# Flamingo gated layer on eight cores: without unread products between the stages, all low parts of the later weights on POOL

## The chip, the cores and the metric

The kernel runs on the 8 cores of one Trainium2 chip. Each core takes half of one batch's rows and all of the weights; the cores don't talk to one another. The metric is the device time of one execution in microseconds, that of the slowest core. Of the kernel before there are three runs: 268.2, 267.2 and 267.51 us, median 267.51. The profile is of one execution that took 267.22 us; on its slowest core, core 7, the first and the last instruction are 265.1 us apart.

Engines: TensorE (PE in the rows; PEld is its weight load), VectorE (DVE), ScalarE (ACT), GpSimd (POOL), SyncE (SP), which here only issues DMAs.

## The reference

Per batch: cross-attention of 2048 rows onto 77 context rows with 8 heads, then a gated feed-forward whose three matrices and whose inputs are rounded in blocks of 16 to a grid of 4-bit numbers:

```
x = x + tanh(g_xattn) * xattn(ctx, layernorm(x), mask, b)
x = x + tanh(g_ffn)   * ffn(layernorm(x))

fp4(v):  scale = max(max|v| over 16 / 6, 1e-12);  q = nearest grid value of v / scale, times scale
ffn(y):  gate = fp4(y) @ fp4(w_gate).T ;  up = fp4(y) @ fp4(w_up).T
         h = silu(gate) * up
         return fp4(h) @ fp4(w_down).T
```

x is (4, 2048, 512), w_gate and w_up (1408, 512), w_down (512, 1408). A core has 1024 rows of x, that is 8 tiles t = 0..7 of 128 rows, or 4 pairs p of tiles.

## The kernel before

The 1408 hidden units are cut into six groups g: five of 256 and one of 128. Each group has three pieces of weights (gate, up, down), 18 pieces in all, and `PIECES` says in which order they are made. A cell (p, g) is one pair of tiles with one group; `CELLS` gives the order of the 24 cells. Products are made in two halves: an operand is split into a high part, rounded to the matmul's own type, and a low part, the rest; a product is then hi*hi + hi*lo + lo*hi, three matmuls per 128 inputs. So a gate-up step is 12 matmuls and a down step is 6 (3 for the last group).

All five engines work in order, each through a list of steps written out by hand (`SYNC_STEPS`, `VECTOR_STEPS`, `GPSIMD_STEPS`, `SCALAR_STEPS`, `TENSOR_STEPS`). A step is a name and a number; it waits for its inputs on semaphores, and whatever stands behind it on its engine waits with it. The steps that matter here:

- Attention, numbered by half tiles (two per tile) unless said otherwise: LN and LP (statistics of tile t on VectorE, then on POOL), Q (normalized tile, ScalarE), QT and QC (its transposes on TensorE, their copy on ScalarE), SC (logits, TensorE; SC n also needs Y n-2, as the bank is used again), SM (maxima, VectorE), EX (exponentials, ScalarE), PT and PC (transposes and copy), PV (times the values, TensorE), Y (division and sum into x, VectorE).
- Quantization of a tile of x: Z and XP (statistics), XN, XS (scales), XU (division by them, POOL), XR (codes, ScalarE), XQ (rounding to the grid, VectorE), XG (times the scales, POOL), XT (transposes, TensorE), XH and XL (high and low parts).
- Weights, piece n: WA and WD (loads by SP; WD fills one of three buffers, so WD n waits until piece n-3 is used up), WS (scales, VectorE), WB and WE (the scales go through DRAM and come back spread out), WU (POOL), WR (ScalarE), WQ (VectorE), WG (POOL), WC (high part, ScalarE), WF (low part). Pieces 0 and 1 come through TensorE instead (WT, WH, WL). WF of pieces 2 to 8 is on POOL, of pieces 9 to 17 (`LATE_PIECES`) on VectorE, with a semaphore of its own, `late_split`.
- Feed-forward: GU n (gate and up of tile n % 2 of cell n // 2), SI and HM (silu, product), HS, HU, HR, HQ, HG, HT, HH, HL (the same quantization for h, by cells; the last cells by single tiles), DN (down products), DO (sum into x), OS (store).

`wait_for_weights` (L923 ff.) makes a GU or DN wait until all pieces up to its own are made, by the semaphores that `split_by` (L430) picks. W n in TensorE's list calls `keep_warm` (L931): n matmuls of 256 columns whose result nobody reads (L936). Before the list there are 16 and 20 of them at the head, around the transposes of the keys (L942).

Of the kernel before, what the change touches and what calls it, by code (L numbers as in the profile page):

```python
# [203 lines left out]
VECTOR_STEPS = """
LN0 B0 WS0 LN1 SM0 SM1 WS1 LN2 Y0 Y1 SM2 WQ0 Z0 LN3 SM3 LN4 Y2 WQ1 WS2 SM4 WL0 Y3 XS0 WL1 SM5 Y4 Z1 WS3
SM6 Y5 WL2 XQ0 LN5 SM7 WL3 Z2 XS1 Y6 WQ2 Y7 XQ1 SM8 XL0 SM9 WS4 LN6 Y8 Z3 Y9 SM10 XS2 SM11 WQ3 XL1 XQ2 WS5
Y10 Y11 SM12 Z4 LN7 XS3 SM13 Z5 XL2 XS4 HM0 XQ3 Y12 WS6 HM1 HS0 WQ4 XQ4 HM2 XS5 XL3 HQ0 Y13 HM3 SM14 HS1
Z6 WQ5 XQ5 HM4 XL4 WS7 HM5 HQ1 SM15 HL0 XL5 XS6 HS2 HL1 HM6 WS8 HQ2 HM7 HS3 Y14 XQ6 Y15 Z7 WQ6 HL2 HM8 HQ3
HM9 HS4 XS7 DO0 WS9 XQ7 XL6 HQ4 HL3 HM10 DO1 WQ7 HM11 XL7 HS5 WS10 HQ5 DO2 HM12 HM13 HS6 WQ8 HQ6 HM14 HM15
HS7 HL4 DO3 WS11 HL5 HQ7 WQ9 HM16 WS12 HM17 HS8 WQ10 HL6 HM18 HQ8 WF9 HM19 DO4 HL7 HS9 WF10 WS13 HQ9 DO5  # L210
HM20 HM21 WQ11 HS10 WS14 HL8 HM22 HQ10 HM23 WF11 WQ12 HS11 DO6 WS15 HM24 HQ11 WF12 HM25 WQ13 HS12 HL9 WQ14
HM26 WF13 DO7 HM27 HS13 WS16 HQ12 HL10 HL11 WF14 HM28 HQ13 DO8 HM29 HS14 WQ15 HM30 WS17 HQ14 HM31 HL12
HL13 DO9 HM32 HL14 HM33 HS15 WQ16 WF15 DO10 HQ15 HS16 DO11 HM34 HQ16 HM35 WQ17 HL15 HS17 DO12 HQ17 HM36
WF16 HM37 HS18 DO13 HQ18 HL16 HM38 DO14 HM39 HS19 WF17 HQ19 HL17 HM40 HS20 DO15 HM41 HM42 HL18 HQ20 HL19
HS21 DO16 HQ21 HS22 HM43 HS23 HL20 HQ22 HQ23 DO17 HM44 HS24 DO18 HM45 HS25 HQ24 HL21 DO19 HM46 HM47 HL22
HS26 HQ25 HL23 DO20 HL24 HQ26 DO21 HL25 HL26 DO22 DO23
# [14 lines left out]
PC11 WC3 QC6 SI0 EX12 XN4 XH2 EX13 XR3 PC12 SI1 Q7 PC13 XR4 SI2 WR4 SI3 XN5 QC7 XH3 HR0 WC4 WR5 XR5 XH4
SI4 SI5 HH0 HR1 EX14 XH5 XN6 EX15 HH1 SI6 PC14 SI7 XR6 HR2 PC15 WC5 HH2 WR6 SI8 HR3 SI9 XN7 XH6 XR7 HR4
SI10 HH3 WR7 SI11 WC6 XH7 SI12 SI13 HR5 HH4 WC7 HR6 WR8 SI14 SI15 WR9 HH5 HR7 WC8 HH6 SI16 SI17 WR10 SI18
WC9 HH7 HR8 SI19 WC10 WR11 SI20 SI21 HR9 HH8 WC11 SI22 HR10 SI23 WR12 HH9 WC12 HR11 SI24 SI25 WR13 WR14
# [10 lines left out]
DN0 XT6 DN1 GU11 DN2 HT3 DN3 GU12 XT7 HT4 DN4 GU13 DN5 GU14 DN6 GU15 HT5 GU16 DN7 GU17 HT6 GU18 HT7 GU19  # L245
DN8 GU20 DN9 GU21 DN10 HT8 DN11 GU22 DN12 GU23 HT9 GU24 DN13 GU25 HT10 GU26 DN14 GU27 HT11 GU28 DN15 GU29
DN16 GU30 HT12 DN17 GU31 HT13 DN18 GU32 DN19 GU33 HT14 DN20 GU34 DN21 GU35 DN22 HT15 DN23 GU36 DN24 HT16
DN25 GU37 DN26 GU38 DN27 HT17 GU39 DN28 HT18 DN29 GU40 DN30 GU41 DN31 HT19 GU42 DN32 GU43 DN33 HT20 GU44
# [817 lines left out]
```

## Time and profile before

| what | core 7, the slowest |
|---|---|
| time of the profiled execution | 267.22 us |
| span on the core | 265.1 us |
| TensorE busy | 258.2 us, 97% |
| VectorE busy | 194.8 us, 73% |
| POOL busy | 176.4 us, 67% |
| ScalarE busy | 131.8 us, 50% |
| chain that ended last, TensorE's share | 69% |
| chain that ended last, POOL's share | 12% |

An engine's busy share is a mean over stages with different limits. TensorE's ends are modelled and overlap: a matmul of 512 columns has a row of some 0.39 us, while the next one starts 0.23 us after it. The time that a product takes is therefore read from start to start. A row of the timeline is: start, duration, engine, line, operation, written tile <- read tiles, shapes, how many, and in brackets the idle time of the engine just before it and what ended it.

### The profile page before, as it was taken

To read this page: it belongs to the slowest core of one execution; us is meant where nothing else is said; L and a number is where in the kernel's file an instruction comes from. 1 tells how busy PE (TensorE), PEld (TensorE's weight loads), DVE (VectorE), ACT (ScalarE), POOL (GpSimd) and SP (SyncE) were. 2 spreads that over 40 slices of the span, in tenths; PEclk is the share of its full clock that TensorE was granted. 3 is DMA by queue.
4 is the path that set the end of the run, shared out by engine and by line. 5 is a ranking of instruction groups with operands and counts; after the bars stand their busy time and mean duration, and the time that the engine had idled before them with its cause. 6 is when DMAs were issued, how large, how long until landed. Compare 5 with 4: busy or idle time off the path is not lost.

```text
span 265.1 us, 4467 instructions; the slowest of 8 cores (263.0 to 265.1 us)
## 1 busy us (share of the span) xinstructions
PE 258.2 (97%) x1432; PEld 218.5 (82%) x1432; DVE 194.8 (73%) x486; ACT 131.8 (50%) x271; POOL 176.4 (67%) x176
## 2 busy tenths in 40 slices
...
GB/s 136 271 159 0 145 150 206 85 209 107 195 65 14 87 208 4 194 123 175 76 137 90 240 103 115 159 97 104 4 132 37 4 0 0 0 7 53 61 83 119
DMA packets 15213, 27.52 MB, mean 104 GB/s; under 512 B 6665, under 2 KB 6921, under 8 KB 15190
## 3 DMA queue, kind: packets, MB, share of 16 engines
...
## 4 chain that ended last, share of the span: by engine, by line
PE 69%; POOL 12%; DVE 9%; issue 4%; ACT 2%; DMA 2%; SPq 0%; ACTq 0%
PE gu L1004 10%; PE gu L1002 10%; PE gu L1003 10%; PE tr L923 8%; PE down L1026 5%; PE down L1028 5%; PE down L1027 5%; POOL h L575 5%; PE att L977 5%; PE down L936 5%; POOL w_in L612 3%; POOL w_in L620 3%; PE att L964 2%; DMA xn<-ctx_kv 2%; DVE w_scales L764 1%
## 5 line engine op out<-in xcount | busy, mean ns | idle before, releaser
L1002 PE MATMUL gu<-wgu_hi,xT_hi 128*128 128x512 f32 (+1 forms) x192 | 73.3, 382 | 0.0
L1004 PE MATMUL gu<-wgu_hi,xT_lo 128*128 128x512 f32 (+1 forms) x192 | 71.7, 373 | 0.0
L1003 PE MATMUL gu<-wgu_lo,xT_hi 128*128 128x512 f32 (+1 forms) x192 | 71.3, 371 | 0.0
L575 POOL TENSOR_TENSOR h<-codes,scales 128x512 f32<-128x512 f16 (+2 forms) x27 | 26.9, 996 | 31.1 <-DVE codes L780 31.0
L1004 PEld LDWEIGHTS gu<-wgu_hi,xT_lo 128*128 128x128 f32 x192 | 36.1, 188 | 6.6
L1002 PEld LDWEIGHTS gu<-wgu_hi,xT_hi 128*128 128x128 f32 x192 | 36.3, 189 | 6.0
L1003 PEld LDWEIGHTS gu<-wgu_lo,xT_hi 128*128 128x128 f32 x192 | 36.2, 189 | 6.1
L575 POOL TENSOR_TENSOR h<-h,scales 128x512 f32<-128x512 f32 (+2 forms) x27 | 26.1, 967 | 21.3 <-DVE scales L773 21.2
L620 POOL TENSOR_TENSOR w_in<-codes,w_spread 128x1024 f32<-128x1024 f16 (+1 forms) x16 | 35.2, 2200 | 4.5 <-DVE codes L780 4.5
L780 DVE TENSOR_SCALAR codes<-codes 128x544 uint16<-128x544 uint16 (+3 forms) x53 | 24.6, 471 | 14.9 <-ACT codes L641 14.7
L1026 PE MATMUL down<-wd_hi,hT_hi 128*128 128x512 f32 x82 | 33.3, 406 | 0.6 <-DVE wd_lo L875 0.6
L1028 PE MATMUL down<-wd_hi,hT_lo 128*128 128x512 f32 x82 | 32.2, 392 | 0.0
L1027 PE MATMUL down<-wd_lo,hT_hi 128*128 128x512 f32 x82 | 32.0, 391 | 0.0
L743 ACT ACTIVATE h<-gu 128x256 f32<-128x256 f32 (+1 forms) x48 | 16.7, 362 | 30.2 <-PE gu L1004 15.7
L612 POOL TENSOR_TENSOR w_in<-w_in,w_spread 128x1024 f32<-128x1024 f32 (+1 forms) x16 | 30.4, 1900 | 0.7 <-DMA w_spread<-spread 0.7
L913 DVE SCALAR_TENSOR_TENSOR x<-down,columns,x 128x512 f32<-128x512 f32 x22 | 16.2, 737 | 16.6 <-PE down L1028 16.6
L641 ACT ACTIVATE codes<-w_in 128x1024 f16<-128x1024 bf16 (+1 forms) x18 | 17.7, 984 | 20.4 <-POOL w_in L612 16.7
L885 DVE TENSOR_TENSOR h<-gu,h 128x256 f32<-128x256 f32 (+1 forms) x48 | 18.4, 388 | 11.5 <-ACT h L743 11.4
L641 ACT ACTIVATE codes<-h 128x512 f16<-128x512 bf16 (+2 forms) x27 | 14.9, 551 | 23.7 <-POOL h L575 23.5
L936 PE MATMUL down<-ident 128*128 128x256 bf16 x148 | 24.7, 308 | 1.5 <-POOL ident L560 1.5
L757 ACT ACTIVATE hT_hi<-tr 128x512 fp32r<-128x512 f32 (+2 forms) x27 | 13.5, 513 | 15.2 <-PE tr L923 15.2
L936 PEld LDWEIGHTS down<-ident 128*128 128x128 bf16 x148 | 16.4, 113 | 4.6 <-POOL ident L560 1.5
...
## 6 DMA issues: line engine op xcount, KB each, us to landing
...
```

Of the source, the lines that this page charges most:

```text
L575: pool.tensor_tensor(blocks(buf), blocks(src[:, 0:n]), of_blocks(of[:, 0:n // BLOCK]), ALU.mult).then_inc(done, 1)
L612: pool.tensor_tensor(buf, buf, factors, ALU.mult).then_inc(w_units, 1)
L620: pool.tensor_tensor(by_chunk(buf, n), code[:, 0:piece_size(n)].rearrange("p (o c) -> p c o", c=factors.shape[1]), factors, ALU.mult).then ...
L641: act.activation(gapped_code(code, buf.shape[1]), cut, ACT.Copy, scale=CODE * PAST).then_inc(made, 1)
L780: dve.tensor_scalar(run_of(bits, m, CODE_ROW), gapped_code(bits, m), ROUNDER, ROUNDER, ALU.add, ALU.subtract).then_inc(done, 1)
L936: pe.matmul(down[:, 0, 0:KEEP_COLS], bits[:, 0:P], bits[:, 0:KEEP_COLS], start=True, stop=True)
L1002: pe.matmul(dst, xT_hi[:, t, k, :], hi, start=(k == 0), stop=False)
L1003: pe.matmul(dst, xT_hi[:, t, k, :], lo, start=False, stop=False)
L1004: last = pe.matmul(dst, xT_lo[:, t, k, :], hi, start=False, stop=(k == KD - 1))
L1026: pe.matmul(sum_bank(number), hi, wd_hi[:, slot, k, :], start=first, stop=False)
L1027: pe.matmul(sum_bank(number), hi, wd_lo[:, slot, k, :], start=False, stop=False)
L1028: last = pe.matmul(sum_bank(number), lo, wd_hi[:, slot, k, :], start=False, stop=end)
```

## The change

TensorE's list loses all W steps, 112 products; the 36 at the head stay. WF of pieces 9 to 17 goes from VectorE's list to POOL's and counts on `w_split` like the others; `LATE_PIECES`, `split_by` and `late_split` go. With that the orders of pieces, of cells and of all five lists are written anew: the first cell of group 2 is the eighth (it was the ninth), the down pieces of groups 0 and 1 change places, as do gate and up of group 2, the down pieces of groups 2 and 3 and gate of group 5 change places among themselves. No step but W is added or taken away. The durations of the steps' instructions are those of before, except that a WF now is POOL's.

```diff
-LATE_PIECES = 9
-PIECES = [(1, "up"), (1, "gate"), (0, "gate"), (0, "up"), (1, "down"), (0, "down"), (2, "gate"), (2, "up"),
-          (4, "up"), (3, "gate"), (3, "up"), (4, "gate"), (2, "down"), (5, "gate"), (3, "down"), (5, "down"),
+PIECES = [(1, "up"), (1, "gate"), (0, "gate"), (0, "up"), (0, "down"), (1, "down"), (2, "up"), (2, "gate"),
+          (4, "up"), (3, "gate"), (3, "up"), (4, "gate"), (3, "down"), (2, "down"), (5, "gate"), (5, "down"),
           (5, "up"), (4, "down")]
-CELLS = [(0, 1), (0, 0), (1, 1), (1, 0), (2, 0), (2, 1), (3, 1), (3, 0), (0, 2), (1, 2), (2, 2), (0, 3), (3, 2),
-         (0, 4), (2, 3), (1, 3), (3, 3), (2, 4), (1, 4), (0, 5), (2, 5), (1, 5), (3, 4), (3, 5)]
+CELLS = [(0, 1), (0, 0), (1, 0), (1, 1), (2, 1), (2, 0), (3, 0), (0, 2), (3, 1), (1, 2), (2, 2), (0, 3), (3, 2),
+         (0, 4), (1, 3), (3, 3), (2, 3), (2, 4), (0, 5), (2, 5), (1, 5), (1, 4), (3, 4), (3, 5)]
 SYNC_STEPS = """
-XD1 WD1 V0 XD2 WD2 XD3 XD4 WA2 WA3 WB2 XD5 WE2 WD3 WB3 WA4 XD6 WE3 WD4 WB4 WA5 WE4 WD5 XD7 WB5 WE5 WA6 WD6
+XD1 WD1 V0 XD2 XD3 WD2 XD4 WA2 XD5 XD6 WB2 WA3 WE2 WD3 WB3 WA4 WE3 XD7 WB4 WA5 WD4 WE4 WB5 WD5 WA6 WE5 WB6
...
 VECTOR_STEPS = """
-SM6 Y5 WL2 XQ0 LN5 SM7 WL3 Z2 XS1 Y6 WQ2 Y7 XQ1 SM8 XL0 SM9 WS4 LN6 Y8 Z3 Y9 SM10 XS2 SM11 WQ3 XL1 XQ2 WS5
+SM6 WS3 Y5 XQ0 WL2 XS1 SM7 WQ2 WL3 Z2 Y6 XQ1 Y7 SM8 XL0 SM9 WS4 Z3 Y8 LN6 WQ3 SM10 Y9 XL1 XS2 SM11 Z4 XS3
...
 GPSIMD_STEPS = """
-LP0 WU0 LP1 WU1 LP2 WG0 XP0 LP3 LP4 WG1 XU0 XP1 WU2 LP5 XG0 XP2 XU1 WG2 XG1 WU3 LP6 WF2 XP3 XU2 WG3 XG2
-WF3 XP4 LP7 XU3 WU4 XU4 XG3 XP5 WU5 HU0 XG4 WG4 XU5 HG0 HU1 XP6 XG5 WF4 HG1 WU6 XU6 HU2 WG5 HG2 WF5 XG6
-HU3 XP7 WG6 HG3 XU7 HU4 WU7 XG7 HG4 WF6 WG7 HU5 WU8 WF7 HU6 HG5 WU9 WG8 HU7 HG6 HG7 WG9 WU10 WF8 HU8 WG10
-HG8 WU11 HU9 HG9 WG11 HU10 WU12 HG10 WU13 WG12 HU11 HG11 WG13 WU14 HU12 WG14 WU15 HU13 HG12 HG13 WG15 HU14
+LP0 LP1 WU0 LP2 WU1 XP0 WG0 LP3 XU0 LP4 XP1 WG1 LP5 WU2 XG0 XU1 WG2 XP2 XG1 WU3 WF2 XP3 LP6 WG3 XU2 WF3
+XG2 XP4 XU3 WU4 LP7 XG3 XP5 HU0 WG4 XU4 WU5 HG0 XG4 HU1 WF4 HG1 XU5 WG5 XP6 XG5 WU6 WF5 XU6 HU2 WG6 HG2
+XP7 HU3 XG6 WU7 XU7 HG3 HU4 XG7 WG7 WF6 HG4 WF7 HU5 WU8 HG5 WU9 HU6 WG8 HG6 WG9 HU7 WU10 HG7 WF8 WG10 WF9
+HU8 WF10 HG8 WU11 HU9 HG9 WG11 WU12 HU10 WF11 HG10 WG12 HU11 WU13 HG11 HU12 HG12 WG13 WF12 WF13 HU13 WU14
...
 SCALAR_STEPS = """
-WH3 EX6 XN1 PC6 EX7 WR2 QC4 PC7 Q5 XN2 XR1 XH0 EX8 EX9 PC8 PC9 WC2 QC5 WR3 Q6 EX10 XH1 EX11 XR2 XN3 PC10
+WH2 Q4 XN1 PC6 WR2 WH3 EX7 QC4 XR1 PC7 XH0 WC2 Q5 EX8 EX9 PC8 PC9 QC5 WR3 XN2 XH1 EX10 XN3 Q6 WC3 EX11 XR2
...
 TENSOR_STEPS = """
-QT0 W5 SC0 W1 SC1 W9 PT0 W3 PT1 W8 PV0 W1 QT1 PV1 W2 SC2 W2 SC3 W4 PT2 W1 QT2 W1 PV2 W11 PT3 WT0 SC4 WT1
-PV3 W7 PT4 SC5 PV4 W3 QT3 W6 PT5 WT2 SC6 PV5 WT3 W9 SC7 PT6 W5 PV6 W1 QT4 PT7 W6 XT0 PV7 SC8 W6 SC9 W6 PT8
-W3 PT9 PV8 XT1 QT5 PV9 W2 SC10 W6 SC11 GU0 PT10 W1 PT11 W1 PV10 QT6 PV11 XT2 W2 SC12 GU1 SC13 PT12 GU2
-PV12 PT13 GU3 QT7 PV13 XT3 GU4 SC14 XT4 GU5 SC15 HT0 GU6 XT5 GU7 HT1 PT14 GU8 PV14 PT15 GU9 PV15 HT2 GU10
+QT0 SC0 SC1 PT0 PT1 PV0 QT1 PV1 SC2 SC3 QT2 PT2 PV2 SC4 PT3 WT0 PV3 PT4 SC5 PV4 QT3 WT1 SC6 PT5 WT2 PV5
+PT6 SC7 WT3 QT4 PV6 PT7 XT0 PV7 SC8 SC9 PT8 PT9 PV8 QT5 XT1 PV9 SC10 GU0 SC11 PT10 GU1 PT11 PV10 QT6 PV11
+XT2 GU2 SC12 GU3 XT3 SC13 PT12 GU4 PV12 PT13 QT7 GU5 PV13 HT0 SC14 XT4 GU6 SC15 HT1 GU7 PT14 DN0 PT15 XT5
+PV14 GU8 PV15 DN1 GU9 DN2 HT2 GU10 DN3 GU11 XT6 DN4 HT3 XT7 GU12 DN5 GU13 HT4 GU14 DN6 GU15 HT5 DN7 GU16
...
-        def split_by(pieces):
-
-            if pieces > LATE_PIECES:
-                return late_split, pieces - LATE_PIECES
-            return w_split, pieces - TURNED
...
-                        sync.wait_ge(*split_by(n - W_BUFS + 1))
+                        sync.wait_ge(w_split, spread_before(n - W_BUFS + 1))
...
-                elif stage == "WF":
-                    dve.wait_ge(w_rounded, spread_before(n + 1))
-                    lo, hi = w_operand(wgu_lo, wd_lo, n), w_operand(wgu_hi, wd_hi, n)
-                    dve.tensor_tensor(lo, by_chunk(w_piece(n)[0], n), hi.bitcast(F32), ALU.subtract
-                                      ).then_inc(late_split, 1)
...
-                    pe.wait_ge(*split_by(pieces))
+                    pe.wait_ge(w_split, spread_before(pieces))
```

## Rows read from the trace of the kernel before

**Rows 1.** Spans and granted clock of two cores: first to last instruction, mean clock

```profile
core 4: 263.3 us, clock 1.000
...
core 7: 265.1 us, clock 1.000
```

**Rows 2.** TensorE of core 7 in order of time, up to the first gate-up product

```profile
6.20 4.47 PE L936 MATMUL down<-ident 128*128 128x256 bf16 x20
...
50.80 0.39 PE L961 MATMUL att<-wd_hi 128*128 128x308 f32 x1
...
52.77 0.50 PE L1002 MATMUL gu<-wgu_hi,xT_hi 128*128 128x512 f32 x1
```

**Rows 3.** TensorE of core 4 in order of time, the head

```profile
4.84 2.35 PE L936 MATMUL down<-ident 128*128 128x256 bf16 x20
...
9.87 1.14 PE L936 MATMUL down<-ident 128*128 128x256 bf16 x9
12.48 0.66 PE L923 MATMUL tr<-ident,sp 128*77 128x128 f32 x4 [1.46 <-ACT sp L695]
```

**Rows 4.** TensorE of core 7 in order of time, two later places

```profile
123.87 0.63 PE L923 MATMUL tr<-ident,h 128*128 128x128 f32 x4
124.25 0.47 PE L1002 MATMUL gu<-wgu_hi,xT_hi 128*128 128x512 f32 x1
...
177.80 0.39 PE L1026 MATMUL down<-wd_hi,hT_hi 128*128 128x512 f32 x1
...
179.16 0.39 PE L1002 MATMUL gu<-wgu_hi,xT_hi 128*128 128x512 f32 x1
```

**Rows 5.** Stretches of core 7: length, busy us of PE, PEld, DVE, ACT, POOL; clock, DMA

```profile
10.70:52.80 42.10, 41.47 (x337) 36.49 (x335) 37.35 (x96) 34.35 (x81) 29.05 (x40) 1.00 0.44 136
24.30:52.80 28.50, 28.19 (x233) 25.23 (x230) 27.54 (x71) 24.77 (x59) 20.79 (x29) 1.00 0.45 134
52.80:100.00 47.20, 47.11 (x272) 40.92 (x272) 43.61 (x116) 38.53 (x75) 44.13 (x45) 1.00 0.42 125
60.90:120.80 59.90, 59.90 (x316) 51.31 (x315) 52.38 (x136) 39.05 (x73) 55.42 (x50) 1.00 0.36 111
121.00:177.00 56.00, 56.00 (x261) 46.71 (x260) 40.79 (x86) 23.99 (x40) 47.37 (x29) 1.00 0.47 136
185.00:262.00 77.00, 76.49 (x395) 64.48 (x393) 45.34 (x125) 20.09 (x50) 27.91 (x32) 1.00 0.13 40
```

**Rows 6.** One stretch of core 7, the unread products alone (PE, PEld)

```profile
10.70:52.80 42.10, 15.71 (x108) 10.71 (x108) 1.00 0.44 136
```

**Rows 7.** VectorE of core 7 in order of time, two places

```profile
49.76 0.42 DVE L832 TENSOR_TENSOR x<-att,x 128x256 f32<-128x256 f32 x1
...
166.39 1.21 DVE L875 TENSOR_TENSOR wd_lo<-w_in,wd_hi 128x1024 fp32r<-128x1024 f32 x1
```

**Rows 8.** One stretch of core 7, VectorE's low parts alone (DVE)

```profile
10.70:262.00 251.30, 13.47 (x9) 1.00 0.34 101
```

**Rows 9.** POOL of core 7 in order of time, six places

```profile
58.50 2.37 POOL L625 TENSOR_TENSOR wgu_lo<-w_in,wgu_hi 128x1024 fp32r<-128x1024 f32 x1 [0.24 <-ACT wgu_hi L730]
...
118.37 2.40 POOL L625 TENSOR_TENSOR wgu_lo<-w_in,wgu_hi 128x1024 fp32r<-128x1024 f32 x1 [0.77 <-ACT wgu_hi L730]
...
145.50 2.02 POOL L612 TENSOR_TENSOR w_in<-w_in,w_spread 128x1024 f32<-128x1024 f32 x1
...
152.67 2.44 POOL L620 TENSOR_TENSOR w_in<-codes,w_spread 128x1024 f32<-128x1024 f16 x1 [0.88 <-DVE codes L780]
155.06 1.06 POOL L575 TENSOR_TENSOR h<-h,scales 128x512 f32<-128x512 f32 x1
...
166.56 1.96 POOL L575 TENSOR_TENSOR h<-codes,scales 128x512 f32<-128x512 f16 x1 [1.82 <-DVE codes L780]
```

**Rows 10.** Two stretches of core 3 at its end: busy PE, PEld, DVE, ACT, POOL, granted clock

```profile
260.00:263.00 3.00, 0.28 (x2) 0.00 (x0) 0.75 (x1) 0.00 (x0) 0.00 (x0) 1.00 0.42 159
263.00:265.00 2.00, 0.00 (x0) 0.00 (x0) 0.00 (x0) 0.00 (x0) 0.00 (x0) 1.00 0.00 0
```

More of the change, by code:

```diff
@@ L197 @@
 SYNC_STEPS = """
-XD1 WD1 V0 XD2 WD2 XD3 XD4 WA2 WA3 WB2 XD5 WE2 WD3 WB3 WA4 XD6 WE3 WD4 WB4 WA5 WE4 WD5 XD7 WB5 WE5 WA6 WD6
-WA7 WB6 WE6 WB7 WA8 WE7 WA9 WB8 WD7 WA10 WE8 WD8 WD9 WB9 WE9 WD10 WA11 WB10 WE10 WA12 WB11 WE11 WA13 WD11
-WB12 WE12 WD12 WA14 WB13 WE13 WD13 WA15 WD14 WB14 WE14 WB15 WA16 WD15 WE15 WD16 WB16 WA17 WE16 WB17 WE17
-WD17 OS0 OS1 OS2 OS3 OS4 OS5 OS6 OS7
+XD1 WD1 V0 XD2 XD3 WD2 XD4 WA2 XD5 XD6 WB2 WA3 WE2 WD3 WB3 WA4 WE3 XD7 WB4 WA5 WD4 WE4 WB5 WD5 WA6 WE5 WB6
+WA7 WD6 WE6 WB7 WA8 WE7 WD7 WB8 WA9 WE8 WD8 WA10 WB9 WD9 WE9 WB10 WA11 WD10 WE10 WB11 WA12 WE11 WD11 WD12
@@ L202 @@
+WA13 WB12 WE12 WD13 WA14 WB13 WE13 WB14 WA15 WE14 WD14 WB15 WA16 WE15 WD15 WB16 WE16 WD16 WA17 WB17 WD17
+WE17 OS0 OS1 OS2 OS3 OS4 OS5 OS6 OS7
 """
 VECTOR_STEPS = """
-LN0 B0 WS0 LN1 SM0 SM1 WS1 LN2 Y0 Y1 SM2 WQ0 Z0 LN3 SM3 LN4 Y2 WQ1 WS2 SM4 WL0 Y3 XS0 WL1 SM5 Y4 Z1 WS3
-SM6 Y5 WL2 XQ0 LN5 SM7 WL3 Z2 XS1 Y6 WQ2 Y7 XQ1 SM8 XL0 SM9 WS4 LN6 Y8 Z3 Y9 SM10 XS2 SM11 WQ3 XL1 XQ2 WS5
-Y10 Y11 SM12 Z4 LN7 XS3 SM13 Z5 XL2 XS4 HM0 XQ3 Y12 WS6 HM1 HS0 WQ4 XQ4 HM2 XS5 XL3 HQ0 Y13 HM3 SM14 HS1
-Z6 WQ5 XQ5 HM4 XL4 WS7 HM5 HQ1 SM15 HL0 XL5 XS6 HS2 HL1 HM6 WS8 HQ2 HM7 HS3 Y14 XQ6 Y15 Z7 WQ6 HL2 HM8 HQ3
@@ L209 @@
[L209 to L213, printed above, removed]
@@ L214 @@
-WF16 HM37 HS18 DO13 HQ18 HL16 HM38 DO14 HM39 HS19 WF17 HQ19 HL17 HM40 HS20 DO15 HM41 HM42 HL18 HQ20 HL19
-HS21 DO16 HQ21 HS22 HM43 HS23 HL20 HQ22 HQ23 DO17 HM44 HS24 DO18 HM45 HS25 HQ24 HL21 DO19 HM46 HM47 HL22
-HS26 HQ25 HL23 DO20 HL24 HQ26 DO21 HL25 HL26 DO22 DO23
+LN0 B0 WS0 SM0 LN1 SM1 WS1 LN2 Y0 Y1 SM2 WQ0 Z0 LN3 SM3 LN4 Y2 XS0 SM4 WS2 Y3 WL0 Z1 WQ1 SM5 Y4 LN5 WL1
+SM6 WS3 Y5 XQ0 WL2 XS1 SM7 WQ2 WL3 Z2 Y6 XQ1 Y7 SM8 XL0 SM9 WS4 Z3 Y8 LN6 WQ3 SM10 Y9 XL1 XS2 SM11 Z4 XS3
+XQ2 LN7 WS5 Y10 HM0 Y11 HM1 XQ3 SM12 Z5 HS0 XL2 WQ4 XS4 HM2 SM13 XL3 WS6 Y12 HQ0 HM3 XQ4 HS1 XS5 HM4 Y13
@@ new lines @@
+HQ1 SM14 HL0 XL4 WQ5 SM15 HM5 Z6 HL1 XQ5 HS2 HM6 WS7 XS6 Y14 XL5 WQ6 HM7 Y15 DO0 HQ2 XQ6 Z7 HS3 WS8 XS7
+HM8 HL2 HQ3 HM9 HS4 DO1 XQ7 WQ7 XL6 WS9 HM10 HL3 XL7 HQ4 HM11 HS5 WS10 HL4 DO2 HQ5 HM12 HM13 HS6 WQ8 HL5
+DO3 HQ6 HM14 HM15 WQ9 HS7 WS11 HQ7 HM16 WQ10 DO4 HM17 HL6 HS8 HM18 WS12 HQ8 DO5 HM19 HS9 HL7 WQ11 HQ9 HM20
+WS13 HL8 HM21 HS10 HM22 HQ10 DO6 WQ12 HM23 HS11 WS14 HL9 HM24 HM25 HQ11 HS12 HQ12 HL10 HM26 WQ13 HM27 HL11
+WS15 HS13 HM28 DO7 HM29 HQ13 WS16 WQ14 DO8 HS14 HQ14 HM30 DO9 HM31 HL12 HL13 HS15 WQ15 HL14 HM32 WS17 HQ15
@@ L217 @@
+WQ16 DO10 HM33 HS16 HQ16 DO11 HM34 HM35 HS17 HL15 HQ17 DO12 HL16 HM36 DO13 HL17 WQ17 HM37 HS18 HM38 DO14
+HM39 HQ18 HS19 HM40 HL18 HQ19 HM41 HS20 DO15 HQ20 DO16 HM42 HS21 HS22 HQ21 HM43 HS23 HL19 DO17 HL20 HM44
+HQ22 HL21 HM45 HQ23 HS24 HL22 DO18 HQ24 HS25 DO19 HM46 HQ25 HM47 HS26 HL23 DO20 HL24 HQ26 DO21 HL25 HL26
+DO22 DO23
 """
 GPSIMD_STEPS = """
-LP0 WU0 LP1 WU1 LP2 WG0 XP0 LP3 LP4 WG1 XU0 XP1 WU2 LP5 XG0 XP2 XU1 WG2 XG1 WU3 LP6 WF2 XP3 XU2 WG3 XG2
-WF3 XP4 LP7 XU3 WU4 XU4 XG3 XP5 WU5 HU0 XG4 WG4 XU5 HG0 HU1 XP6 XG5 WF4 HG1 WU6 XU6 HU2 WG5 HG2 WF5 XG6
@@ L222 @@
-HU3 XP7 WG6 HG3 XU7 HU4 WU7 XG7 HG4 WF6 WG7 HU5 WU8 WF7 HU6 HG5 WU9 WG8 HU7 HG6 HG7 WG9 WU10 WF8 HU8 WG10
-HG8 WU11 HU9 HG9 WG11 HU10 WU12 HG10 WU13 WG12 HU11 HG11 WG13 WU14 HU12 WG14 WU15 HU13 HG12 HG13 WG15 HU14
-HG14 WU16 HU15 HG15 HU16 WU17 WG16 HG16 HU17 HG17 HU18 WG17 HG18 HU19 HG19 HU20 HG20 HU21 HG21 HU22 HU23
-HG22 HG23 HU24 HG24 HU25 HG25 HU26 HG26
+LP0 LP1 WU0 LP2 WU1 XP0 WG0 LP3 XU0 LP4 XP1 WG1 LP5 WU2 XG0 XU1 WG2 XP2 XG1 WU3 WF2 XP3 LP6 WG3 XU2 WF3
+XG2 XP4 XU3 WU4 LP7 XG3 XP5 HU0 WG4 XU4 WU5 HG0 XG4 HU1 WF4 HG1 XU5 WG5 XP6 XG5 WU6 WF5 XU6 HU2 WG6 HG2
```

31 lines of the change are left out of this document (16 added, 15 removed).

## The prediction

> **What bounds the kernel now.** I read four views of the profile. First the spans of the cores: the slowest, core 7, ends 1.8 us after core 4 [rows 1], so the time is core 7's. Its head shows why: its last twenty products of the head take 4.47 us, 0.21 us for 256 columns, which is 1.2 GHz [rows 2]; core 4 runs the same twenty in 2.35 us, 0.11 each, 2.4 GHz [rows 3]. Second, TensorE's rows in order. From GU0, its first gate-up product at 52.77 [rows 2], its products follow one another at 0.227 us (the six of one DN start at 177.80, the next step at 179.16, [rows 4]) to the end, so the end is GU0's start, plus a fixed amount of work, plus whatever stalls. Third, busy time by stage [rows 5]: from 24.3 to 52.8 us VectorE is busy 27.54 of 28.50 us. That stage belongs to VectorE; TensorE looks full only because 108 unread products fill it (15.71 us of modelled time, [rows 6]). Until 100 us VectorE stays near its limit (43.61 of 47.20) and POOL beside it (44.13). Fourth, POOL's queue: 55.42 of 59.90 us busy between the low parts of pieces 3 and 7, 47.37 of 56.00 after them, but 27.91 of 77.00 past 185 us [rows 5]. POOL is the second bound, up to about 180 us.
>
> **Part 1: the 112 unread products go.** At 0.11 us they are 12 us of TensorE, yet I cost them near nothing, because they stand in waits. Core 4 shows it: nine of them start at 9.87, and after them TensorE still waits 1.46 us for ScalarE's exponentials before its transposes at 12.48 [rows 3]. Where they overran an input, they cost tenths. The four behind GU0 were real work: 0.4 us. The bounds: nothing at all, or a gain of 12 us if every one had delayed something; VectorE's 0.96 us of idle time in 28.5 [rows 5] makes nothing the nearer end.
>
> **Part 2: GU0 is taken one step earlier.** Before, TensorE goes SC10, six unread products, SC11, GU0; SC11 waits for Y9. Now GU0 follows SC10 directly. SC10 to GU0 is 1.97 us with six products (0.66) in it, so one SC is (1.97 - 0.66) / 2 = 0.66 us. SC10 needs Y8, whose last instruction ends at 50.18 [rows 7]. VectorE's steps ahead of Y8 are the same as before but for Z3 in the place of LN6, statistics of the same form, so Y8 stays where it is. (In SP's list loads of x move ahead of the first weight loads; if one came late, VectorE would wait; the 0.96 us that it idles in the stage hides little more, and I put it at nothing, as VectorE still takes the weights of pieces 0 and 1 in the old order.) GU0 then starts between 50.18 + 0.15 + 0.66 = 51.0 and 50.80 + 0.66 = 51.5 (SC10 as it was): 1.8 to 1.3 us earlier. SC11 is not saved, it follows GU0.
>
> **Part 3: POOL takes nine low parts from VectorE.** VectorE loses 13.47 us [rows 8], past 140 us, where it has time. POOL gains six of 2.4 us (2.40 for piece 7, [rows 9]) and three of half the size, put at 1.2: 17.9 us. Something comes back: while VectorE makes a low part, POOL's scaling of h takes 1.96 us (at 166.56, beside VectorE's at 166.39) in place of some 1.06 (at 155.06) [rows 7, 9]. Four scalings are stretched so; without it POOL gains some 4 us.
> The Trainium skill, "SBUF — State Buffer", section "Who interferes with whom", calls the port pair that the two engines share an exclusive lock. The rows above look like that. By the rule the whole overlap goes with the move, by the rows the same 4 us.
>
> What counts is when POOL delivers against when TensorE asks. *First deadline, pieces 6 and 7 (group 2).* Group 2's first cell is now the eighth, not the ninth. From GU0 to it took 124.25 - 52.77 = 71.5 us [rows 2, 4]. Ahead of it now stand two GU less (2 x 2.73), one DN less (1.36), one HT less (0.38, [rows 4]), no unread products (0.44), and one SC more (0.66): 64.5 us. TensorE asks at 51.0 to 51.5 + 64.5 = 115.5 to 116.0; with GU0 unmoved it would be 117.3. POOL: WF3 ended at 60.87 [rows 9]; up to WF7 it now has HU5 (1.06) and WU8 (2.02) less and XG2 (put at 1.0) more: 55.42 - 2.0 = 53.4 us. WF7 ends at 114.3 with no idle time, at 118.8 with the 4.5 us of before. Some of that idle was for ScalarE's rounding (0.77 at 118.37), which now stands earlier in ScalarE's list; I take 2.6 us and 116.9. (DN1, which now comes earlier too, asks for piece 5 out of the same queue; that lateness is counted once.) So GU14 stalls about 1.2 us, and of the 1.55 us won 0.35 is left.
> *Second deadline, piece 13 (group 2's down weights).* From WF7 to WF13 POOL does eight HU (1.06), eight HG (1.05), six WU (2.02), six WG (2.44) and six WF (2.40): 58 us. TensorE from GU14 to DN16: 17 GU, 10 DN, 8 HT = 46.4 + 13.6 + 3.0 = 63.0 us. POOL may idle 5 us. Before, it idled 8.6 in 56 [rows 5], for VectorE's codes above all (1.82 at 166.56); low parts now stand in some of those waits. Bounds 4 and 8.6 us, I take 6: 0.9 us late.
> Queued behind a late low part: on SP the load of the piece three later, which waits for it alone, and behind that load the scale traffic of SP; on POOL the next HG, for whose transposes TensorE waits. These are the same POOL lateness. Pieces 14 to 17 come due past 200 us, where POOL is idle most of the time: nothing, and nothing more than 2.4 us at the one piece that comes last.
>
> **Sum.** -1.55 + 1.2 + 0.9 = +0.5 us. The profiled execution took 267.22 us (span 265.1); the median of the runs is 267.51, 0.3 above. Forecast: 268.0 us, no change. By the bounds: -1.8 with no stall, 265.7, up to -1.3 + 2.8 + 3.6 = +5.1, 272.6.
>
> **Rivals.**
> *The clock falls (slower).* In the stage of attention TensorE's own work is 41.47 - 15.71 = 26 of 42.1 us [rows 5, 6]; with the fillers gone there are pauses. On core 4 the one from 9.87 to 12.48 becomes 2.6 us [rows 3]. For it: on core 7 the head's products still ran at 1.2 GHz up to 10.67 [rows 2], after the sixteen ahead of them. Against it: at the end of core 3 the granted clock is still 1.00 up to 265, with 0.28 us of TensorE behind 260 [rows 10], a longer pause than any here. Price: a head run longer at 1.2 GHz put core 7 1.8 us behind core 4 [rows 1]; one or two such episodes in the stage, 2 to 4 us: 270.5 us. It decides from the first pause in which the clock falls; if it stayed at 1.2 GHz throughout, 26 us would become 52 and GU0 up to 10 us later.
> The Trainium skill, "TensorE: Matmul & The Clock Gate", section "Loop structure matters more than you think", says that a loop which waits between its products runs them at the lower clock. By that rule this rival holds in full; the rows so far give it a quarter.
> *POOL becomes the bound (slower).* If it idles in one of the two stretches as it did before: -1.55 + 2.8 + 0.9 = +2.2, or -1.55 + 1.2 + 3.6 = +3.3: 270.2 us. It decides from the low part that TensorE finds missing. For it: the stretches leave POOL 2 and 5 us. Against: most of its waits are for codes, and a low part fits into them.
> *The early GU0 is kept (faster).* If POOL loses its idle time, both deadlines hold: 267.5 - 1.8 = 265.7, with the fillers' tenths 265.5. Against: VectorE has 0.96 us to spare before GU0 and 3.6 in the next 47.
>
> **How the numbers follow.** Forecast 0.36, clock 0.24, POOL 0.18, early GU0 0.22. A measurement of this kernel tells 0.5%, 1.3 us, from no change. Faster: the last case and a little of the forecast, 0.24; within: 0.34; slower: 0.42. The likeliest case alone is 266.2 to 269.0; the range reaches into the cases of both signs, 264.8 to 271.8, leaving out the ends of both.
>
> **What would show it.** GU0 at 51.0 to 51.5 on core 7 (part 2); the granted clock 1.00 in every window from 12 to 53 us (else the clock rival); VectorE still over 95% busy from 24 to 50 (part 1); POOL's scalings of h never above 1.3 us (part 3); a stall of TensorE near 116 us released by POOL's low part of group 2, and one near 180. I am wrong if GU0 comes later than 52.8 at a full clock, or if TensorE stalls for more than 3 us on POOL.

## The result, and the profile after

The changed kernel takes 274.15 us (median of 5 runs) against 267.51: a ratio of 1.0244, 95% interval [1.0209, 1.0278]. Here and below a time is the median of all runs and a ratio is taken from the fast ones alone; of these five, 302.21 and 274.15 us count as slow, and the other three took 273.00 to 276.01. The changed kernel is slower, and outside the predicted range of 264.8 to 271.8. The profiled execution of it took 276.01 us. Spans and granted clocks of three of its cores:

```profile
core 2: 263.3 us, clock 0.987
core 3: 274.2 us, clock 0.948
...
core 7: 272.2 us, clock 0.954
```

Before, both cores shown had a mean clock of 1.000 and lay 1.8 us apart [rows 1]; now the cores lie 11 us apart, and none of the eight has kept its clock (0.948 to 0.987). The page of core 3 shows where, in forty slices of the span, TensorE's busy share above and its granted clock below:

```profile
PE   5868877799999999999999999999999999999995
...
PEclk9975599957999999999999999999999999999999
```

The dips all lie in the first ten slices, the stage of attention. Stretches of core 3, cut where the clock changes (length, busy time and instructions of PE, PEld, DVE, ACT, POOL; granted clock, DMA share, GB/s):

```profile
12.00:17.10 5.10, 2.93 (x18) 2.24 (x18) 3.59 (x9) 3.26 (x12) 2.10 (x4) 1.00 1.02 351
17.10:34.20 17.10, 14.62 (x61) 13.51 (x62) 10.69 (x29) 8.46 (x21) 9.56 (x16) 0.50 0.06 22
34.20:54.60 20.40, 15.24 (x111) 13.06 (x111) 18.82 (x47) 17.95 (x43) 14.76 (x17) 1.00 0.44 124
54.60:64.90 10.30, 10.30 (x42) 9.56 (x42) 7.08 (x20) 6.25 (x13) 6.18 (x8) 0.50 0.52 159
64.90:120.00 55.10, 55.10 (x314) 48.09 (x313) 47.89 (x125) 39.63 (x76) 51.12 (x47) 1.00 0.35 106
```

For 27.4 us the clock is at 0.50, which is 1.2 GHz; before, the same stage ran at 1.00 throughout [rows 5]. From 24 to 50 us, where over 95% was forecast for VectorE, it is busy 22.25 of 26.00 us on this core, 86%, and in the slow stretch from 17.1 us 10.69 of 17.10: the engine that bounded this stage now waits for TensorE. In order of time on TensorE of core 3:

```profile
14.98 0.66 PE L908 MATMUL tr<-ident,sp 128*77 128x128 f32 x4 [0.91 <-ACT sp L685]
16.16 0.66 PE L908 MATMUL tr<-ident,sp 128*77 128x128 f32 x4 [0.52 <-ACT sp L685]
17.55 1.75 PE L962 MATMUL att<-v,spT 77*128 77x65 f32 x7 [0.72 <-ACT spT L698]
...
61.27 0.82 PE L987 MATMUL gu<-wgu_hi,xT_hi 128*128 128x512 f32 x1
```

The waits ahead of the fall at 17.1 us are 0.91 and 0.52 us long, and the 0.72 us in which it falls: all shorter than the 1.46 us that the kernel before had on core 4 at the place of the first of them, with no fall behind it [rows 3]. GU0 comes at 61.27 us on this core; on core 3 of before it came at 51.16. On the eight cores it now lies between 52.04 and 61.27 (before 50.70 to 52.77).

Behind GU0 little was lost. From GU0 to TensorE's last product it takes 208.0 us on cores 0, 1, 2 and 6, where before it took 208.97 to 209.14 on all eight; on core 3 it is 209.7, as its second slow stretch reaches past GU0 and costs 1.7 us there. The rest of the loss lies ahead of GU0.

### The profile page after: what moved, and what is told of

Its sections match the earlier page's. It is cut to its first block, busy times and chain, and to the rows that moved or that the text cites. A ratio compares the mean times of both kernels' runs of the same rounds, so it can differ in the third digit from the quotient of the medians.

```text
span 274.2 us, 4243 instructions; the slowest of 8 cores (263.3 to 274.2 us)
## 1 busy us (share of the span) xinstructions
PE 256.9 (94%) x1320; PEld 218.8 (80%) x1320; DVE 183.2 (67%) x477; ACT 130.8 (48%) x271; POOL 189.8 (69%) x185
## 4 chain that ended last, share of the span: by engine, by line
PE 87%; DVE 6%; ACT 2%; DMA 2%; issue 1%; SPq 0%; ACTq 0%
PE gu L987 15%; PE gu L989 15%; PE gu L988 15%; PE tr L908 9%; PE down L1011 7%; PE down L1013 7%; PE down L1012 7%; PE att L962 6%; PE att L949 3%; DMA xn<-ctx_kv 2%; PE down L921 1%; PE att L946 1%; ACT sp L685 1%; DVE columns L810 1%; DVE att L818 1%
## 5 line engine op out<-in xcount | busy, mean ns | idle before, releaser
L565 POOL TENSOR_TENSOR h<-codes,scales 128x512 f32<-128x512 f16 (+2 forms) x27 | 24.0, 890 | 22.4 <-DVE codes L770 22.4
L565 POOL TENSOR_TENSOR h<-h,scales 128x512 f32<-128x512 f32 (+2 forms) x27 | 24.3, 901 | 16.5 <-DVE scales L763 16.5
L962 PEld LDWEIGHTS att<-v,spT 77*128 77x128 f32 x128 | 20.1, 237 | 3.4 <-ACT spT L698 3.2
L962 PE MATMUL att<-v,spT 77*128 77x65 f32 x128 | 20.9, 317 | 1.9 <-ACT spT L698 1.7
L615 POOL TENSOR_TENSOR wgu_lo<-w_in,wgu_hi 128x1024 fp32r<-128x1024 f32 (+1 forms) x10 | 21.7, 2173 | 0.0
```

Of the source, the lines that this page charges most:

```text
L565: pool.tensor_tensor(blocks(buf), blocks(src[:, 0:n]), of_blocks(of[:, 0:n // BLOCK]), ALU.mult).then_inc(done, 1)
L962: last = pe.matmul(att[:, n % 2, cols], spT[:, n % 2, hd, :], v[:, n % 2, cols], start=True, stop=True)
```

## The experiments

Each was run beside the kernel before on the same chip, and the ratios are to those runs. "Unread" are the unread products ahead of GU0 beside the head's 36, also called fillers; the stretches at half clock are those of the profiled run that began behind 12 us and ahead of TensorE's end.

| kernel | unread | GU0, first to last core (us) | cores with half clock | time (us) | ratio [95%] |
|---|---|---|---|---|---|
| before | 108 | 50.70 to 52.77 | none | 267.51 | 1 |
| after | 0 | 52.04 to 61.27 | all 8 | 274.15 | 1.0244 [1.0209, 1.0278] |
| e1_after_fill | 102 | 52.0 to 55.9 | 4 | 269.18 | 1.0045 [1.0017, 1.0073] |
| e2_before_nofill | 0 | 51.66 to 58.48 | all 8 | 272.48 | 1.0160 [1.0085, 1.0235] |
| e4_before_pool | 108 | 50.21 to 53.25 | 3, past 150 us | 272.60 | 1.0184 [1.0127, 1.0241] |
| e5_after_fill_dve | 102 | 52.18 to 56.37 | 7, in part past 160 us | 277.29 | 1.0306 [1.0214, 1.0397] |
| e6_fill_moved | 105 | 50.86 to 56.82 | 1 | 266.74 | 0.9985 [0.9949, 1.0021] |
| e7_fill_early | 51 | 49.77 to 59.95 | 4 | 272.98 | 1.0203 [1.0146, 1.0259] |
| e8_fill_late | 54 | 52.56 to 56.91 | all 8 | 272.28 | 1.0182 [1.0131, 1.0233] |
| e9_fill_in_waits | 88 | 49.76 to 53.04 | none | 266.37 | 0.9959 [0.9933, 0.9985] |
| e10_long_head | 88 | 50.25 to 52.20 | none | 266.13 | 0.9945 [0.9925, 0.9964] |
| e11_before_in_waits | 97 | 50.31 to 53.13 | none | 267.42 | 1.0014 [0.9984, 1.0045] |

Theory: the unread products kept the clock, and their absence costs all that was lost. Rivals: the new orders cost by themselves; POOL's nine low parts cost.

**The unread products put back into the changed kernel.** They stand ahead of the same steps as before.

```diff
-QT0 SC0 SC1 PT0 PT1 PV0 QT1 PV1 SC2 SC3 QT2 PT2 PV2 SC4 PT3 WT0
+QT0 W5 SC0 W1 SC1 W9 PT0 W3 PT1 W8 PV0 W1 QT1 PV1 W2 SC2 W2 SC3 W1 QT2 W4 PT2 W1 PV2 SC4 W11 PT3 WT0
...
```

> The changed kernel with 102 unread products put back into TensorE's list, ahead of the same steps as before, all before GU0; its orders and its low parts on POOL stay. Clock theory (all of the loss is TensorE at 1.2 GHz in the stage of attention): granted clock 1.00 on all cores from 12 us on, GU0 at 50.5 to 52.5 as in the kernel before, 208 us from GU0 to TensorE's end as in the changed kernel, so 266 to 267 us, ratio to before 0.995 to 1.000. Rival theory (the new order and POOL's queue bring GU0 late, and the clock only follows): GU0 stays at 54 or later and the time at 270 us or more, ratio 1.01 or more.

Measured 269.18 us: 5 of the 6.6 us come back. Four cores still had one stretch at half clock, and GU0 was late even on those without one, 52.0 at the earliest. TensorE of core 4, which kept its clock:

```profile
21.22 1.11 PE L962 MATMUL att<-v,spT 77*128 77x65 f32 x8 [0.63 <-ACT spT L698]
23.62 0.38 PE L946 MATMUL att<-wd_hi 128*128 128x308 f32 x1 [1.29 <-DVE x L822]
...
24.36 1.36 PE L921 MATMUL down<-ident 128*128 128x256 bf16 x11
25.56 0.60 PE L908 MATMUL tr<-ident,sp 128*77 128x128 f32 x4
```

In the new order SC4 stands ahead of PT3. So the wait of 1.29 us ahead of SC4 stays empty, and the eleven products that belong there come behind it, where they hold up PT3, 2.1 us later than before (23.45). This left two readings: fillers at the wrong place, or an order that costs by itself.

**The kernel before without its fillers.** Only the W steps are taken from its list.

```diff
-QT0 W5 SC0 W1 SC1 W9 PT0 W3 PT1 W8 PV0 W1 QT1 PV1
+QT0 SC0 SC1 PT0 PT1 PV0 QT1 PV1
...
```

> The kernel before with the 112 unread products between its stages taken out and nothing else changed. Clock theory: the granted clock falls to 1.2 GHz between 14 and 18 us on most cores, GU0 on the slowest core at 58 to 61 in place of 52.8, time 273 to 276 us, ratio 1.02 to 1.03. Rival theory (the new order is what costs): clock at most touched, 267 us, ratio 0.995 to 1.005.

Measured 272.48 us, a little below what was expected, with the clock down on all eight cores. Two of them:

```profile
core 3: 271.7 us, clock 0.962
...
core 7: 263.8 us, clock 0.994
```

This edit alone, with the old orders and VectorE's low parts, costs 4 to 5 us (4.3 by the ratio, 4.8 by the medians). The removal of the unread products is therefore enough to make the kernel slower by most of what was seen.

**Fillers by the waits of the new order.** The eleven go ahead of SC4, as ten, and PV2 gets five for one. The diff is against the run that put 102 back.

```diff
-PT2 W1 PV2 SC4 W11 PT3 WT0
+PT2 W5 PV2 W10 SC4 PT3 WT0
```

> The changed kernel with unread products before GU0 again, as in the run that put 102 of them back, but placed by that run's waits: the 11 that stood between SC4 and PT3 become 10 ahead of SC4, where TensorE stood idle for 1.29 us, and PV2 (0.63 us idle) gets 5 for 1; 105 in all. Theory, the clock and nothing else (with its fillers in the waits the new order is as quick as the old): no half-clock stretch between 12 us and the end on any core, PT3 back at 24.4 us on core 4, GU0 at 50.6 to 51.2 us there (before 50.8), 208.0 us of work behind it, 266 to 267 us in all, ratio 0.993 to 0.998. Rival, the new order of the stage costs by itself (SC4 ahead of PT3 in TensorE's list, XN0 ahead of EX3 on ScalarE): full clock, but GU0 stays at 52.0 or later and the time at 268 to 269.5.

Measured 266.74 us, inside the theory's range, and not to be told from the kernel before. TensorE of core 0:

```profile
21.67 1.11 PE L962 MATMUL att<-v,spT 77*128 77x65 f32 x8 [0.20 <-ACT spT L698]
22.61 1.26 PE L921 MATMUL down<-ident 128*128 128x256 bf16 x10
24.07 0.38 PE L946 MATMUL att<-wd_hi 128*128 128x308 f32 x1 [0.20 <-DVE x L822]
...
24.82 0.60 PE L908 MATMUL tr<-ident,sp 128*77 128x128 f32 x4
```

PT3 follows SC4 at once, and GU0 is at 50.86 to 51.51 on the four cores whose clock rose by 5.9 us and stayed. The order costs nothing that shows (51.26 on core 0, 51.06 before). It is no full insurance: in this profiled run core 4 fell once, from 15.3 to 25.6 us, and its GU0 came at 56.82.

```profile
15.30:25.60 10.30, 10.28 (x48) 9.19 (x47) 6.43 (x19) 5.43 (x11) 4.48 (x7) 0.50 0.42 160
25.60:52.80 27.20, 25.70 (x205) 22.45 (x203) 23.69 (x59) 21.46 (x53) 19.80 (x26) 1.00 0.30 93
```

The old places were none either. A core with a mean clock of 0.98, as core 4 has here (0.981), stands in 2 of the 12 executions of this kernel, and in 3 of the 67 of the kernel before that ran beside the experiments (270.02, 270.75 and 271.41 us). These are too few to rank the two.

**One half of the fillers at a time.** The same list with its 51 ahead of PV3 alone (e7), and with its 54 behind PV3 alone (e8).

```diff
-PV3 W7 PT4 SC5 PV4 W3 QT3 WT1 SC6 W6 PT5
+PV3 PT4 SC5 PV4 QT3 WT1 SC6 PT5
...
```

That is the early half alone; for the late half alone the W steps ahead of PV3 go instead, from W5 ahead of SC0 to W10 ahead of SC4.

> The same with only the 51 unread products ahead of PV3, none behind it. If each stretch of thin work pays for itself, the falls at 15 to 24 us go, those from 27 us on stay or come later, and the time lies halfway: 269.5 to 272, ratio 1.007 to 1.016. If the early fall is what brings the later ones (half clock stretches the steps, which opens the later waits), all falls go and it is 266 to 268. If only the late falls cost (the early part stands in waits on VectorE and ScalarE anyway), 272 to 274.

> The same with only the 54 unread products behind PV3, none ahead of it. If each stretch pays for itself: falls at 15 to 24 us as in the changed kernel, none behind about 30 us, 269.5 to 272. If the early fall is what costs, 272 to 274; if the early part stands in waits anyway, 266.5 to 268.5.

Measured 272.98 and 272.28 us: either half alone gives back only 1 to 2 us of 7.4. By the times each falls into a range that speaks against the other (only the late falls cost; only the early fall costs), so the traces have to decide. The early half alone is the more telling. Two cores of one execution, with the same instructions:

```profile
12.00:26.00 14.00, 12.96 (x107) 11.20 (x105) 11.91 (x31) 10.18 (x26) 10.56 (x16) 1.00 0.41 143
26.00:50.00 24.00, 18.82 (x141) 16.60 (x142) 22.57 (x59) 20.61 (x48) 18.51 (x24) 1.00 0.36 110
```

is core 0, GU0 at 50.09, span 261.3 us, faster than any core of before; and

```profile
12.00:26.00 14.00, 12.04 (x61) 10.89 (x62) 9.19 (x24) 7.64 (x20) 6.38 (x10) 0.63 0.46 157
26.00:60.00 34.00, 28.95 (x187) 26.17 (x185) 27.98 (x71) 24.89 (x58) 24.96 (x34) 0.85 0.35 113
```

is core 3, GU0 at 59.95, span 272.8. Four of the eight cores kept the clock and four lost it, and the time is that of the slowest. On the kept ones the late 54 turn out to have cost about 1.1 us: GU0 at 49.77 to 50.44 on cores 0, 4 and 6 against 50.86 to 51.51 with them. The late half alone leaves the first fall as it was, core 5:

```profile
15.10:32.10 17.00, 14.82 (x62) 13.71 (x62) 10.60 (x29) 8.35 (x22) 9.26 (x16) 0.50 0.13 48
32.10:60.00 27.90, 27.00 (x209) 24.08 (x209) 25.38 (x63) 23.62 (x53) 20.76 (x24) 1.00 0.39 115
```

Behind 34 us no core of that run fell. So each half guards mainly its own stretch (the early half not on all cores: core 3 fell at 15.5 us with it), and the reading that the early fall brings the later ones falls: core 5 of the early-only run was at 1.00 up to 44.2 us and then fell.

**Fillers in the waits only.** Core 0 above shows where TensorE waits behind PV3 at a full clock; 37 products go there in place of the 54. The diff is against the run with moved fillers.

```diff
-PV3 W7 PT4 SC5 PV4 W3 QT3 WT1 SC6 W6 PT5 WT2 PV5 PT6 W9 SC7
+PV3 PT4 W6 SC5 PV4 QT3 WT1 W5 SC6 PT5 WT2 W1 PV5 PT6 W7 SC7
...
```

> The run with moved fillers, but behind PV3 its 54 unread products become 37, each group ahead of the step that really waits (read from a core of the early-only run that kept its clock: SC5 waits 0.87 us, SC6 0.74, SC7 0.92, PT7 0.74, SC9 0.57, PT8 0.39, PT9 0.52), none ahead of steps that were late because of them (PT4, PT5, QT4, PV6, XT0). Theory, the clock is kept by what stands in the waits: no half-clock stretch, GU0 at 49.8 to 50.4 us on the cores whose clock rises early (51.0 to 51.5 with 54), 208.0 us behind it, 265 to 266 us in all, ratio 0.989 to 0.994. Rival, the clock needs the products that cost time too: dips behind 27 us on some cores as in the early-only run, 268 to 273 us.

Measured 266.37 us, 0.4% below the kernel before (the interval excludes 1), and above the 265 to 266 expected. Behind 12 us the clock held on all eight cores of the profiled run, and no core of the 12 executions has a mean clock below 0.99. Core 2, a stretch and the place of GU0:

```profile
26.00:50.00 24.00, 22.86 (x178) 19.61 (x178) 22.60 (x58) 20.64 (x47) 18.50 (x24) 1.00 0.36 109
```

```profile
49.33 0.69 PE L949 MATMUL att<-kT,qT 128*128 128x154 f32 x4
49.76 0.49 PE L987 MATMUL gu<-wgu_hi,xT_hi 128*128 128x512 f32 x1
```

TensorE is 95% busy, but VectorE's 22.60 us are those of the kept core without late fillers (22.57), and so is GU0 (49.77 on the earliest of them): fillers in real waits cost nothing that shows. What remains is the spread of the cores: 261.0 to 264.3 us, by when k lands and the clock first rises. That was the next try.

**A longer head.**

```diff
-            keep_warm(16)
+            keep_warm(28)
...
-            keep_warm(20)
+            keep_warm(8)
```

> The same, with the head's 36 unread products split 28 and 8 around the turning of k instead of 16 and 20: on the cores where k lands late (5.7 to 7.5 us against 5.05) TensorE stood idle behind the 16th (4.9 us), its clock came or stayed at half until 9.9 to 12.1 us and GU0 came 1.8 to 3 us later there. If that idle stretch is what makes the late cores late: clock at full from 5.5 us on all cores, the late cores' GU0 within 1 us of the early ones', 263.5 to 265 us, ratio 0.983 to 0.990. Rival, k's turning then comes 1.3 us late on the early cores and delays SC0: 266 us or more.

Measured 266.13 us, short of the 263.5 to 265 expected and not to be told from the run above. The fastest cores lost what the late ones won (261.5 to 264.2 us). Core 3, where k landed late:

```profile
1.51 6.11 PE L921 MATMUL down<-ident 128*128 128x256 bf16 x28 [1.51 <-POOL ident L550]
7.46 0.43 PE L927 MATMUL tr<-ident,xn 77*128 77x77 f32 x4
7.72 1.04 PE L921 MATMUL down<-ident 128*128 128x256 bf16 x8
9.85 0.63 PE L908 MATMUL tr<-ident,q 128*128 128x128 f32 x4 [1.08 <-ACT q L664]
```

k's transposes run at full clock now, but TensorE then waits 1.08 us for q: a late core is late by its data, not only by its clock.

**The rest of the change.** Two runs moved the low parts of pieces 9 to 17 alone, one to POOL in the old orders (e4), one back to VectorE in the new orders with the fillers of the first run (e5). The places in the lists were mine.

```diff
-HQ8 WF9 HM19
+HQ8 HM19
...
-HU8 WG10 HG8
+HU8 WF9 WG10 HG8
...
```

```diff
-WG10 WF9 HU8 WF10 HG8
+WG10 HU8 HG8
...
-HQ8 DO5 HM19
+HQ8 WF9 DO5 HM19
...
```

> The kernel before, fillers and orders kept, with the low parts of pieces 9 to 17 moved from VectorE's list to places in POOL's list some steps behind their WG. Clock theory (POOL plays no part in the loss): within 0.5% of before, 266.5 to 268.8 us, POOL's scalings of h no longer stretched to 2 us. POOL theory (my prediction's third part): TensorE stalls between 145 and 185 us on low parts, 1 to 4 us in sum, 268.5 to 271.5 us.

> As the run with the fillers put back, but the low parts of pieces 9 to 17 on VectorE again, at places of its list that match POOL's: the new orders alone. Clock theory: within 0.5% of the run with the fillers on POOL, 266 to 268 us; some of POOL's scalings of h are stretched to 2 us again. POOL theory: clearly faster than that run, by 1 us or more, since POOL has 17.9 us less.

Measured 272.60 us, ratio 1.0184 [1.0127, 1.0241], and 277.29 us, 1.0306 [1.0214, 1.0397]: both above every range expected. Behind GU0 TensorE stalled 4.2 to 5.3 us in the one and 3.8 to 6.9 in the other, against 0.47 on seven cores of the changed kernel and 1.02 on the eighth. TensorE of core 0 in the first of them:

```profile
149.56 0.47 PE L986 MATMUL gu<-wgu_hi,xT_hi 128*128 128x512 f32 x1 [0.46 <-issue]
...
154.86 0.47 PE L1010 MATMUL down<-wd_hi,hT_hi 128*128 128x512 f32 x1 [2.31 <-DVE x L897]
```

POOL's low part of that group ended at 149.46, 0.1 us ahead of the first of these rows; the second names VectorE. On three cores of the first run the clock fell once behind the wait of 2.3 us, on six of the second with one of 1.8 to 2.1 near 168 us, and on the others, with the same waits, it stayed. So these runs do not price POOL's work; with the places that I chose, either half of the rest alone is slower than both or none. What the other half of the change is worth is asked better the other way: the kernel before, its fillers also sized by its waits.

```diff
-SC1 W9 PT0 W3 PT1 W8 PV0 W1 QT1 PV1
+SC1 W12 PT0 W2 PT1 W6 PV0 QT1 PV1
...
```

> The kernel before (its orders, its low parts on VectorE) with its 112 unread products as 97, sized by the waits that the run of before without them showed (PT0 1.1 to 1.8 us, PT4 0.98, SC7 0.91, PV6 0.74, PT8 0.73 and so on), none behind GU0. This asks what the other half of the change, the new orders with POOL's low parts, is worth once both sides have their fillers in their waits. Theory, the new half is worth about the 1.0 us by which the work behind GU0 became shorter (208.0 against 209.1 us) and 0.3 to 0.8 us ahead of it: no dips, 266.8 to 267.8 us, ratio 0.996 to 1.002, above the 266.4 of the changed kernel with fillers in its waits. Rival, the new half is worth nothing and the gain of that kernel is the trimming alone: 265.5 to 266.5 us, ratio 0.992 to 0.996.

Measured 267.42 us, no change, against 0.9959 for the same with the new orders and POOL's low parts. The two intervals only touch: the other half of the change is worth about 1 us (1.0 by the medians, 1.5 by the ratios; behind GU0 208.8 against 208.0 us on seven cores of each), which the unread products' removal hid. Core 0 shows a part of it:

```profile
180.52 0.47 PE L1025 MATMUL down<-wd_hi,hT_hi 128*128 128x512 f32 x1 [0.58 <-DVE wd_lo L874]
```

This wait for VectorE's low part is in all eight cores of before (0.51 to 0.64 us near 181 us), and in none of the kernels in which POOL makes it.

## Why the prediction was wrong

**The step that failed is the weighing of the clock rival**, whose price was too small as well: it had a chance of 0.24 and 2 to 4 us, and the clock fell on all eight cores of the profiled run and the kernel lost 6.6 us. Three things went wrong in it.

*The evidence against it.* I read the granted clock at the end of core 3 up to 265 us, with 0.28 us of TensorE behind 260 [rows 10], as a long pause that the clock survives. The next microsecond of that core says otherwise:

```profile
265.00:266.00 1.00, 0.00 (x0) 0.00 (x0) 0.00 (x0) 0.00 (x0) 0.00 (x0) 0.52 0.00 0
```

The clock fell at 265.0; my stretch ended there. And a single pause was the wrong measure: on core 3 of after it fell with waits of 0.91, 0.52 and 0.72 us. The pause of 2.6 us that I read off core 4 did not even come: TensorE waits 0.91 us at that place, and the clock of that core fell at 16.5 us all the same. What had changed was the stage as a whole, 2.93 us busy of 5.10 ahead of the fall. The prediction had that number for the stage, 26 of 42.1 us, and did not follow it. The Trainium skill, "TensorE: Matmul & The Clock Gate", section "A second HAM failure mode: psum-queue depth-cycling", tells of products in groups with short idle times between them, under which the clock goes up and down between its two levels and throughput is lost to the falling and rising between the bursts. The trace of after agrees on the clock (0.50 for 27.4 us of core 3, in two stretches); here the loss is read in the products that ran at half clock. By that section this rival would have been the forecast. The section of the Trainium skill that the prediction names instead, "Loop structure matters more than you think", has a long wait for a DMA ahead of every product as its bad case; TensorE's waits in this stage were at most 1.29 us on core 3, so it bore less on this rival than the prediction says.

*The price.* I put one or two episodes at 2 to 4 us. Between the changed kernel and the same with fillers in its waits lie 274.15 - 266.37 = 7.8 us. On core 3 GU0 came 61.27 - 51.92 = 9.35 us later than in that run, with 23.8 us at half clock ahead of it, 0.39 us for each; on core 0 8.28 for 23.9, on core 2 2.28 for 6.8. The end that the prediction named for a clock that stays down throughout, up to 10 us, was near the mark by luck: the clock was down for about half of the stage.

*The slowest of eight.* The prediction priced the episodes of one core. In the runs each core falls or not by itself, and the time is the worst core's. A loss that half of the cores escape, as in the early-only run, still costs in full.

**Part 1** (the fillers cost near nothing, as they stand in waits). Nothing speaks against it for the 51 early ones (behind two of their groups a wait of 0.20 us is left); it is off for the late 54, many of which stood ahead of steps that did not wait: about 1.1 us of GU0 at a kept clock, inside the bounds. What it left out is that products which cost nothing in their waits also did something there.

**Part 2** (GU0 1.3 to 1.8 us earlier). The step "Y8 stays where it is" failed: with 105 fillers SC10 started 1.52 us later than before on core 0 (50.61 against 49.09), and GU0 gained nothing (51.26 against 51.06). With 88, in waits, it is at 49.76 to 50.62 on the five cores whose clock rose by 7.4 us and stayed, where before it was 50.70 to 51.17 on the six that rose by 5.9: some 0.8 us, half of what was forecast. Y8 is late even there: it ends at 48.68 on core 2, against 48.47 on core 0 of before, though core 2 was 0.8 us ahead of it at Y0 (16.41 against 17.24). In the new orders VectorE waits for TensorE's products with the values at two places on the way; before, the first wait was 0.19 us and the second none. VectorE of core 2, fillers in waits:

```profile
22.15 0.18 DVE L816 RECIPROCAL columns<-att 128x4 f32<-128x4 f32 x1 [0.56 <-PE att L962]
...
42.23 0.18 DVE L816 RECIPROCAL columns<-att 128x4 f32<-128x4 f32 x1 [0.51 <-PE att L962]
```

**Part 3** (POOL). The sizes were right: POOL's busy time on the page of the slowest core goes from 176.4 to 189.8 us, +13.4 against 17.9 less 4 (the nine add up to 18.0); no scaling of h takes more than 1.07 us on core 3, where before the longest took 2.12. The two stalls did not come, and with them the rival of a bounding POOL falls. POOL and TensorE of core 3, fillers in waits:

```profile
112.75 2.41 POOL L615 TENSOR_TENSOR wgu_lo<-w_in,wgu_hi 128x1024 fp32r<-128x1024 f32 x1
```

```profile
115.92 0.47 PE L987 MATMUL gu<-wgu_hi,xT_hi 128*128 128x512 f32 x1
```

The low part of piece 7 ends at 115.16, 0.76 us ahead of GU14, which starts without a wait 64.0 us behind GU0 (forecast 64.5). From WF3 to WF7 POOL took 56.0 us, just the 53.4 and 2.6 of the prediction. The mis-sized term is where that stretch begins: I left WF3's end at core 7's 60.87 [rows 9], 9.6 us behind the new GU0, and it is 7.2 us behind it (59.16 and 51.92). At the second deadline POOL is 1.2 us early instead of 0.9 late: 63.6 us from WF7 to WF13 (forecast 64), 64.1 from GU14 to DN16 (63.0), and the 0.76 to begin with.

With the clock kept by fillers, then, the change comes out near the rival of the early GU0 (265.5 us): 266.4. The sign of the result is the clock's.

## What to carry to other kernels

Work whose result nobody reads can still be what keeps TensorE at 2.4 GHz: before it is taken out, look at how thin the stage gets as a whole. Its longest wait told nothing here (0.94 us on a core that fell, 1.46 on one that did not). And read the granted clock on past the end of the stretch that seems to clear it. Such fillers are free when each group stands ahead of the step that really waits, so they are placed anew whenever the order of the steps changes. Where cores fall one by one and the slowest counts, a guard against the fall has to hold on all of them.

## What the runs showed of the chip

- The granted clock fell from 2.4 to 1.2 GHz on cores 2 and 4 of after with no wait of TensorE above 0.94 us between 5 us and the fall (17.4 and 16.5 us), and came back while the same stage went on.
- With the same instructions in one execution, four cores kept 2.4 GHz through the stage and four did not (49.77 to 52.90 against 53.25 to 59.95 us for GU0). What tips a core was not settled: it differs from run to run.
- With 88 unread products of 0.11 us placed in waits no core of the profiled run fell behind 12 us; with 105 placed otherwise one did. Whether the number or the place decides was not tried by itself.
